# Scaling to integers moved from VectorE to ScalarE in the last unit's FFN, with a new order of its steps

**Profile.** How to read it: one execution, slowest core, us unless ns; L and a number is a source line. 1 busy time by engine, 2 the same in 40 slices (tenths; PEclk the granted TensorE clock), 3 DMA queues, 4 the chain that set the end, 5 groups by cost and what they waited for, 6 DMA issues and landing times.

```text
span 339.1 us, 7708 instructions
## 1 busy us (share of the span) xinstructions
PE 308.5 (91%) x2833; PEld 250.6 (74%) x2840; DVE 238.3 (70%) x724; ACT 172.9 (51%) x475; POOL 96.5 (28%) x194
## 2 busy tenths in 40 slices
PE   0899878899999999999999999999999999999465
PEld 0779775667899877787998777788988677788133
DVE  1473477369868679678488686884878768856992
ACT  1637746766512656566115666663146565630460
POOL 6010009154522013555120115562201054540121
PEclk9999979799999999999999999999999999999895
DMA  7998000100000001100000001000000020000001
GB/s 226 333 349 298 1 0 14 27 2 1 2 3 0 2 3 42 35 3 2 0 2 1 3 24 47 7 3 2 2 2 0 2 66 11 3 3 0 0 1 42
DMA packets 14565, 13.22 MB, mean 39 GB/s; under 512 B 5248, under 2 KB 13872, under 8 KB 14528
## 3 DMA queue, kind: packets, MB, share of 16 engines
q1 hardware_dynamic: 13816, 11.54, 11.1%
q10 hardware_dynamic: 712, 1.20, 1.2%
HBM read 10.21 MB, written 1.34 MB: 34 GB/s over the span
## 4 chain that ended last, share of the span: by engine, by line
PE 62%; DVE 10%; issue 10%; POOL 9%; ACT 6%; DMA 2%; POOLq 0%; SPq 0%; DVEq 0%
PE bank_ad L844 10%; PE pt_ps L844 8%; PE y_ps L1113 7%; PE pt_ps L863 5%; PE pt_ps L1091 5%; PE s_ps L896 4%; PE y_ps L1116 4%; PE s_ps L863 4%; POOL p_txt_n L545 3%; PE s_ps L1071 3%; DMA late<-in_x 2%; POOL wo_lo L527 2%; DVE amax L1305 2%; PE bank_ad L1071 2%; PE pt_ps L1092 2%
## 5 line engine op out<-in xcount | busy, mean ns | idle before, releaser
L545 POOL TENSOR_TENSOR p_txt_n<-late,row_inv 128x256 f32<-128x256 f32 x64 | 39.2, 612 | 46.9 <-DVE row_inv L1437 44.9
L718 ACT ACTIVATE late<-s_ps,neg_max 128x164 f32<-128x164 f32 x64 | 24.8, 393 | 19.2 <-DVE neg_max L1431 19.1
L1447 DVE COPY late<-pt_ps 128x256 f32<-128x256 f32 x64 | 26.3, 411 | 7.0 <-PE pt_ps L1092 6.7
L1113 PE MATMUL y_ps<-pt_img,v_bd 72*64 72x164 f32 x256 | 30.3, 315 | 0.0
L730 ACT ACTIVATE y_hi<-y_ps 128x328 fp32r<-128x328 f32 x32 | 14.2, 444 | 30.0 <-PE y_ps L1116 30.0
L1431 DVE TENSOR_REDUCE neg_max<-s_ps 128x2 f32<-128x328 f32 x32 | 15.8, 494 | 18.1 <-PE s_ps L1076 18.0
L718 ACT ACTIVATE late<-bank_ad,neg_max 128x164 f32<-128x164 f32 x64 | 24.8, 396 | 6.0 <-DVE neg_max L1431 6.0
L515 POOL TENSOR_TENSOR amax<-amax,w_coef 128x1 f32<-128x1 f32 (+1 forms) x12 | 2.3, 188 | 89.5 <-DVE late L1309 89.5
L1091 PE MATMUL pt_ps<-ident,p_txt_n 128*128 128x128 f32 x128 | 25.7, 291 | 0.9 <-POOL p_img_n L545 0.8
L1116 PE MATMUL y_ps<-late,v_txt 128*64 128x128 f32 x256 | 24.9, 272 | 0.0
L1459 DVE TENSOR_TENSOR y_lo<-y_ps,y_hi 128x328 fp32r<-128x328 f32 x32 | 15.8, 492 | 9.9 <-ACT y_hi L730 9.8
(11 more groups left out here) (226 smaller groups left out, 932.5 us busy)
## 6 DMA issues: line engine op xcount, KB each, us to landing
v_bd<-v_img SPq DMA_DIRECT2D x16, 72.0 KB
q_or_o_nat<-in_L_attn_w_q SPq DMA_DIRECT2D x1, 1024.0 KB, 12.3
k_nat<-in_L_attn_w_k SPq DMA_DIRECT2D x1, 1024.0 KB, 14.8
pt_img<-in_L_attn_w_v SPq DMA_DIRECT2D x1, 1024.0 KB, 17.0
late<-in_L_ffn_w_gate SPq DMA_DIRECT2D x1, 1024.0 KB, 11.2
late<-in_L_ffn_w_up SPq DMA_DIRECT2D x1, 1024.0 KB, 11.8
late<-in_L_ffn_w_down SPq DMA_DIRECT2D x1, 1024.0 KB, 11.4
q_or_o_nat<-in_L_attn_w_o SPq DMA_DIRECT2D x1, 1024.0 KB, 6.3
```

What stands on the lines that cost most here:

```text
L545: ins = nc.gpsimd.tensor_tensor(dst[:, j % NQ, :, :], probs[:, j % NP, :, cols], row_inv[:, j % NP, :].unsqueeze(2).to_broadcast([P, 2, co ...
L718: ins = nc.scalar.activation(probs[:, j % NP, h, :], score_banks[j % 2][:, h, 0:T], ACT.Exp, bias=neg_max[:, j % NP, h:h + 1], accum_out=r ...
L1113: nc.tensor.matmul(out[rows, :], v_bd[:, s, p, e, :], pt_img[:, j, :], start=True, stop=False, skip_group_check=True)
L1447: nc.vector.tensor_copy(pt_txt[:, k % NT, :], pt_ps[:, k % 2, 0:2 * P])
```

**Timings so far.**

- time, median of 3 runs: 341.23 us (340.28 to 343.51)
- time of the profiled execution: 340.9 us
- its span: 339.1 us
- granted TensorE clock, mean: 0.972
- busy: PE / DVE / ACT / POOL: 308.5 / 238.3 / 172.9 / 96.5 us
- last projection product of the last unit starts: 312.16 us
- last addition starts: 336.35 us

**Computes.**

```python
def act_quant(x):
    scale = 127.0 / clip(max(abs(x), axis=-1), 1e-5)
    return clip(round(x * scale), -128.0, 127.0) / scale

def bitlinear(x, w):                     # weight_quant: ternary weights
    return act_quant(x) @ weight_quant(w).T

h = h + attention(layernorm(h))
x = layernorm(h)
g = bitlinear(x, w_gate)                 # 256 -> 1024
u = bitlinear(x, w_up)
out = h + bitlinear(square(relu(g)) * u, w_down)   # 1024 -> 256
```

**Modification.** In the last unit ScalarE does the scaling (an Identity activation with a scale for each row and MAGIC as bias) instead of VectorE; a column that holds MAGIC is set at the start. In the list, "mult" of tile 1's second half stands ahead of the norm of tiles 2 and 0, "turn" of tile 1 ahead of tile 0's first "up", "mult" of tile 0's first half ahead of "scale" of tile 2, and "down" of tile 1 ahead of "scale" of tile 0.

```diff
 LAST_PLAN = [
     ("sum", (1,), 0), ("norm", (1,), 0), ("project", 2, 0), ("project", 0, 0), ("x_t", 1, 0), ("up", 1, 0),
-    ("up", 1, 1), ("sum", (2, 0), 0), ("mult", 1, 0), ("norm", (2, 0), 0), ("x_t", 2, 0), ("x_t", 0, 0),
-    ("mult", 1, 1), ("scale", 1, 0), ("up", 2, 0), ("mult", 2, 0), ("up", 2, 1), ("mult", 2, 1), ("up", 0, 0),
-    ("turn", 1, 0), ("scale", 2, 0), ("mult", 0, 0), ("up", 0, 1), ("mult", 0, 1), ("scale", 0, 0),
-    ("down", 1, 0), ("turn", 2, 0), ("down", 2, 0), ("turn", 0, 0), ("down", 0, 0),
+    ("up", 1, 1), ("sum", (2, 0), 0), ("mult", 1, 0), ("mult", 1, 1), ("norm", (2, 0), 0), ("x_t", 2, 0), ("x_t", 0, 0),
+    ("scale", 1, 0), ("up", 2, 0), ("mult", 2, 0), ("up", 2, 1), ("mult", 2, 1), ("turn", 1, 0), ("up", 0, 0),
+    ("mult", 0, 0), ("scale", 2, 0), ("up", 0, 1), ("mult", 0, 1), ("down", 1, 0), ("scale", 0, 0), ("turn", 2, 0),
+    ("down", 2, 0), ("turn", 0, 0), ("down", 0, 0),
 ]
...
+        magic = sb("magic", [P, 1], F32)
...
+                        elif kind == "scale" and not unit:
+
+                            act.wait_ge(hid_chain, last.after(HID_LINKS, 4 * (place + 1)))
+                            nc.scalar.activation(hid[0:n, place % 2, :], hid[0:n, place % 2, :], ACT.Identity, bias=magic[0:n, :],
+                                                 scale=amax[0:n, t, 3:4]).then_inc(hid_q_ready, 1)
...
+                    nc.vector.memset(magic[:, :], MAGIC)
...
-                            nc.vector.tensor_scalar(h, h, am[:, 3:4], MAGIC, ALU.mult, ALU.add).then_inc(hid_q_ready, 1)
+                            if unit:
+                                nc.vector.tensor_scalar(h, h, am[:, 3:4], MAGIC, ALU.mult, ALU.add).then_inc(hid_q_ready, 1)
```

**After the run.** Run time went up by 2.7%.

The changed kernel takes 351.25 us (median of 4 runs, 349.88 to 352.05) against 342.06 us for the kernel before (4 runs, 340.28 to 343.51): ratio 1.0271, 95% interval 1.023 to 1.0312, some 9.2 us slower. Forecast were 347.3 us, range 344.9 to 349.4, so the kernel is slower than the range allowed.

A forecast was written before the change was run, and what follows sets the result against it. The prediction took the last unit's FFN as one serial chain with no engine full and followed ScalarE's order: 5.9 us to tile 0's last product plus 0.3 tail, sum +6.2, predicting 347.3 us from 341.23, range 344.9 to 349.4.

The forecast's parts named there:

- the scaling of tile 1 delays tile 2's gate: Last FFN, ScalarE: tile 1's scaling stands ahead of tile 2's gate, so its Relu starts near 323.95, 2.8 us later.
- the order on VectorE: Last FFN: VectorE takes tile 2's maximum only behind tile 0's first product; 2.25 us of scalings taken off it are swallowed.
- the steps up to tile 0's last product: Last FFN, from tile 2's gate through tile 0's upper gate: product ends at 334.8 instead of 328.94, 5.9 us later.
- the tail behind it is unchanged but for 0.3 of slower scaling: Everything behind tile 0's last product in the last FFN: only 0.3 us longer, from slower scaling.
- the scaling itself: ScalarE's scaling of 1,024 elements: estimated at 1.05 us, against VectorE's 0.75.
- The rival of the forecast: ScalarE's scalings fit into waits, VectorE sets the pace: about 340 us; within 1% had 0.07, faster by over 1% 0.03.

**Why the prediction had the direction and the first part of the chain right, and the size too small.**

Forecast was a kernel 6.1 us slower (347.3 from 341.23 us); measured were 9.2 us (351.25 against 342.06). The times below are read from one execution of each kernel, from the start of tile 1's transposes in the last FFN to the start of the last addition. This stretch took 24.07 us before and 32.69 after, 8.62 more; the forecast's terms add up to 6.2 for it. The other differences between 347.3 and 351.25 us are 0.8 us by which the kernel before measured more than 341.23, and 0.6 us that the stretch does not show.

**The main cause.** The last unit's FFN is a chain through all the engines with idle time on each of them. The change put operations into in-order queues ahead of work that was ready, or was ready sooner than they were. What a place costs was measured by moving only the operation in its queue and leaving its engine and length as they were. With the scalings of tiles 1 and 2 behind the gates (Relu and Square) of tiles 2 and 0 on ScalarE, instead of ahead of them, the stretch was 3.5 us shorter (kernel 346.42 instead of 351.25 us). With tile 2's row maximum ahead of tile 0's product on VectorE it was 2.6 us shorter (348.08 us), and with the scaling of tile 0 behind tile 2's transposed copy on ScalarE 1.3 us (349.23 us). These overlap: with three moves at once (tile 1's scaling behind tile 2's gate, tile 2's maximum first, tile 0's scaling behind the copy) 4.6 us of 8.6 came back (345.76 us). The trace shows the queues held in order: ScalarE sat idle 3.12 us ahead of the scaling of tile 0, while the copy behind it had had its input for 1.9 us. The Trainium skill says under "PSUM — Partial Sum Buffer", "Engine vs sequencer instructions", that the queues of ScalarE and VectorE are strictly first in, first out. The trace agrees.

**Right: the scaling of tile 1 delays tile 2's gate.** The forecast had the first Relu of tile 2 2.8 us later. From the start of the stretch it is 8.90 us before (321.18 - 312.28) and 11.66 after: 2.76. Of these, 0.99 stand already with the new order alone and the scaling still on VectorE (9.89), where tile 1's second product stands ahead of the norm; the forecast had 0.9 for that.

**Right: the order on VectorE.** The forecast had tile 2's maximum wait for tile 0's first product, and all of the 2.25 us that three scalings had taken on VectorE swallowed. The maximum did run right behind that product, at 331.70, after VectorE had sat idle for 1.92 us ahead of it. The new order alone, with the scaling left on VectorE, made the stretch 3.42 us longer (kernel 344.67 against 342.37 us), the scaling on ScalarE in the old order 5.62 us (347.55 us).

**Too small: the steps up to tile 0's last product.** The forecast was 5.9 us later; the product ends 336.90 - 313.71 = 23.19 into the stretch against 328.94 - 312.28 = 16.66, 6.5 later. The missing 0.6 lies between tile 2's first Relu and tile 0's: the forecast took 0.3 us of waiting for TensorE there, and ScalarE waited 0.53 ahead of tile 2's second gate and 0.45 ahead of the transposed copy, 0.98 together. The 0.53 could have been read before the change, where the same Relu (at 322.97) waited as long; the 0.45 is new. TensorE was at its lower clock there. Both kernels between 323.3 and 328.3 us, before and then after (the columns are time, then busy us and count of PE, PEld, DVE, ACT and POOL, then the granted clock, the DMA share and GB/s):

```profile
323.30:328.30 5.00, 3.85 (x26) 1.86 (x24) 4.50 (x10) 4.14 (x7) 1.66 (x4) 1.00 0.00 0
```

```profile
323.30:328.30 5.00, 3.34 (x13) 1.28 (x12) 1.48 (x5) 3.48 (x5) 1.19 (x2) 0.50 0.01 3
```

Before, TensorE worked almost without a gap from 320.0 to 323.3 us (3.29 us, at 0.50), and was granted 1.00 (2.4 GHz) in the 5 us behind. After, it was busy for 1.26 us from 320.0 to 323.3, also at 0.50, and stayed at 0.50 (1.2 GHz) in the 5 us behind. The eight transposes of tile 1 took 1.06 us instead of 0.62. How much of the 0.6 is the clock was not tried by itself.

**The step that failed: "the tail behind it is unchanged but for 0.3 of slower scaling".** That sentence of the forecast stood for all that comes after tile 0's last product. From there to the last addition it took 7.41 us before and 9.50 after, 2.09 more, which leaves 1.8 us that the forecast had not. In order: tile 1's last addition now stands ahead of tile 0's maximum on VectorE, 0.28; from the maximum's start to the end of the scaling 3.17 instead of 2.69, 0.48; and 1.31 between the end of tile 0's cast on GpSimd and its transposes, 1.37 instead of 0.06 (a further 0.02 lies behind). I had followed ScalarE's order for the gates and stopped doing so for the tail: tile 2's transposed copy was held behind the scaling of tile 0, tile 2's down product waited for the copy (TensorE idle 4.10 us ahead of it), and tile 0's transposes stood behind that product on TensorE with their input ready. Moving that one scaling behind the copy left 0.06 us between cast and transposes and made the stretch 1.34 us shorter (kernel 349.23 us), the whole of the term.

**A mis-sized term: the scaling itself.** Estimated at 1.05 us from a copy and a Square; measured 1.24, of which the next operation on ScalarE overlaps 0.09 (324.22 + 1.24 against a start at 325.37). The Trainium skill, "ScalarE: Activation LUTs", "What ACT_TABLE_LOAD costs", gives 186 ns plus 0.833 ns for each element, and about 93 ns more for each pointer operand. This activation has two of them, a factor and a bias for each row; an estimate by that page, 186 + 0.833 x 1024 + 2 x 93 = 1225 ns, is near the measured 1.24 us. The one table load of each kernel is at its start, 1.3 us; none stands in the stretch. That agrees with what the Trainium skill says on the same page under "Table sets: the hidden batching unit", that identity lies in every set.

**The rival of the forecast.** It was about 340 us, if ScalarE's scalings fitted into waits and VectorE alone set the pace. Before the change VectorE was the busiest engine of the stretch, 19.15 of 24.70 us between 312.2 and 336.9. But with the three scalings moved to ScalarE in the old order, which took 2.25 us off VectorE, the kernel was 5.2 us slower (347.55 against 342.37 us): the longer scalings and what they held up in ScalarE's queue cost more than VectorE was spared. The Trainium skill, "Perfetto Trace Analysis", "Identifying the Most-Contended Engine", says to optimise the engine of highest occupancy first. Here its relief by this move did not pay; a relief that loads no other queue was not tried.

**What stays open.** With three places mended the stretch is still 3.99 us longer than before. From tile 0's last product to the last addition it is 342.26 - 334.10 = 8.16 us, 0.75 over before: again the addition of tile 1 ahead of the maximum, and the slower scaling. The rest, 3.24 us, was not taken apart by a run. The rows show where it comes in. Tile 2's first Relu stands 9.89 us into the stretch instead of 8.90, 0.99 later, with tile 1's second product ahead of the norm. Tile 2's second Relu, behind tile 1's scaling, stands at 12.19 instead of 10.69, 1.50 later. Tile 0's first Relu stands at 15.60 instead of 12.06, 3.54 later. So the largest piece, 2.04 us, arises just ahead of it, where the new list has tile 1's transposes and their copy: ScalarE sat idle 1.25 us for that copy, which took 1.02. The old list had tile 0's first gate ahead of the copy. This fourth place stands in every kernel with the new list and no run moved it back, so what it is worth is not shown.

**To carry to other kernels.**

Before an operation is moved to an engine with more idle time, write down that engine's queue to the very end and ask of each item behind the new one when its input is ready; the cost is the wait for the new item's input and its length together, as far as the item behind it could have started. Here tile 1's scaling held tile 2's gate back 1.88 us, 0.73 of them waiting for its factor and 1.15 its own time. Where the wait is long, as the 3.12 us ahead of tile 0's scaling, work that is ready can go first at no cost. Do the same for an order that is changed for the sake of one engine: every engine that walks the list gets it. The last tile deserves the most care, as nothing behind it can absorb a wait.

**What the runs showed of the hardware.**

A releaser in the timeline is inferred and can mislead. With the change, tile 2's first product reads [2.62 <-POOL late L517] in VectorE's rows, as if it waited for tile 1's cast, which the program does not ask for (its wait there is on a count of zero casts):

```profile
325.98 0.63 ACT L646 ACTIVATE late<-late 128x512 f32<-128x512 f32 x1
...
326.81 0.69 DVE L1306 TENSOR_TENSOR late<-s_ps,late 128x512 f32<-128x512 f32 x1 [2.62 <-POOL late L517]
```

With the scalings moved behind the gates the cast came later, the same product named ScalarE ([0.77 <-ACT late L651]), and the gap behind the Square was the same 0.20 us (324.83 to 325.03, against 326.61 to 326.81). The program has the product wait for that Square, so it waited for ScalarE in both.
